# ScalarE copies the carries of the rank groups, and VectorE's product waits for that copy

## The diff under test

The carry copy from PSUM leaves VectorE's stream and goes to ScalarE's: that of group 0 ahead of everything else there, that of group g+1 at the head of what ScalarE does beside group g, so ahead of its cell copies. ScalarE waits for the ranks of the group; VectorE waits for the ranks and then for the carry's semaphore before its product. PE's waits are as they were.

```diff
--- before.py
+++ after.py
@@ -1880,7 +1880,7 @@
                         x_low(v, XAT[g - 2])
                     v.wait_ge(rank.sem, g + 1)
                     if CARRY[g][0]:
-                        v.tensor_copy(CAR[:, g % 2, :], PS[g % 2][:, (GT - 1) * NB:GT * NB]).then_inc(*car.inc())
+                        v.wait_ge(car.sem, CARRY[g][1])
                     v.tensor_tensor(PRD[g % 2], PS[g % 2][:, 0:GT * NB].rearrange("p (c b) -> p c b", b=NB),
                                     OH[g % 3][:, :, :], ALU.mult).then_inc(*prod.inc())
                     if i + 2 < w.groups:
@@ -2285,10 +2285,16 @@
             n = 4 if i < SG - 1 else 2
             s.copy(PC[:, i % 2, 0:n, 1, :], RT[:, 0:n, :]).then_inc(*part2.inc())
 
+        def carry_scalar(s, g):
+            if CARRY[g][0]:
+                s.wait_ge(rank.sem, g + 1)
+                s.copy(CAR[:, g % 2, :], PS[g % 2][:, (GT - 1) * NB:GT * NB]).then_inc(*car.inc())
+
         def sort_scalar(s):
             s.wait_ge(consts.sem, CONST_ALL)
             for i in range(3):
                 s.copy(RECA[i][:, :, 18:20], ONE[:, 0:1].unsqueeze(2).broadcast_to([P, 64, 2])).then_inc(*rec_made.inc())
+            carry_scalar(s, 0)
             records_scalar(s, WIN[0])
             for w in WIN:
                 if w.q == LAG:
@@ -2297,6 +2303,8 @@
                     s.wait_ge(flags.sem, 1)
                 for i in range(w.groups):
                     g = w.g0 + i
+                    if g + 1 < NG:
+                        carry_scalar(s, g + 1)
                     if i == 6 and w.q < 24:
                         records_scalar(s, WIN[w.q + 1])
                     if g in XAT:
```

## The computation

```
src_h = h[src] @ W_msg.T + b_msg
emb = edge_embed[edge_type]
messages = segment_sum(src_h + emb, dst, N)
h_new = gru_cell(messages, h)
x = layernorm(x + h_new)
# three layers on the edges with src and dst exchanged
src = x[ei[1]]
h = x[src] + ee            # the later two: concat([x[src], ee])
agg = segment_sum(h, ei[0], N)
h = relu(batchnorm(agg @ w1 + b1)) @ w2 + b2
```

## Where the time went without the edit

| | before |
|---|---|
| time, median of three runs | 7911.89 us (7902.18 to 7933.97) |
| profiled execution, its own time | 7912.8 us |
| span of the profile | 7911.0 us |
| PE busy | 6066.3 us (77%) |
| VectorE busy | 3489.0 us (44%) |
| ScalarE busy | 1469.9 us (19%) |
| GpSimd busy | 4788.3 us (61%) |
| carry copy on VectorE | 429 times, mean 255 ns |
| product with the one-hots on VectorE, between 600 and 2300 us | 275 times, mean 558 ns |

### One profiled run, no edit

One profiled execution on the slowest core, in us unless ns is written; L12 is line 12 of the kernel. 1 busy time (PEld: TensorE's weight loads), 2 busy tenths in 40 slices (PEclk: granted clock), 3 DMA queues, 4 the chain that ended last, 5 costly groups with the idle time before them and its releaser, 6 DMA issues. The chain is left out here.

```text
span 7911.0 us, 88724 instructions
## 1 busy us (share of the span) xinstructions
PE 6066.3 (77%) x28807; PEld 2868.6 (36%) x28807; DVE 3489.0 (44%) x14291; ACT 1469.9 (19%) x2862; POOL 4788.3 (61%) x4959
## 2 busy tenths in 40 slices
PE   3466666666666466666699899998888988888888
PEld 1133333333332233333344444444443444444443
DVE  6566666666665455555444444422122222222222
ACT  1133333333332112222222212210000000000000
POOL 6555555556555666666366666666666666666664
PEclk9988888888888677777799999999999999999999
DMA  6378777988888433333477777776767767666765
GB/s 219 75 183 197 179 188 184 208 189 202 195 200 192 123 96 100 102 103 101 147 224 231 219 219 229 231 236 209 213 207 214 214 209 240 208 207 200 210 206 167
DMA packets 1390704, 1478.16 MB, mean 187 GB/s; under 512 B 818695, under 2 KB 1131926, under 8 KB 1390246
## 3 DMA queue, kind: packets, MB, share of 16 engines
q1 hardware_dynamic: 1177750, 1123.36, 50.3%
q0 software_dynamic: 212496, 349.08, 17.2%
HBM read 1024.47 MB, written 280.48 MB: 165 GB/s over the span
## 5 line engine op out<-in xcount | busy, mean ns | idle before, releaser
L2782 POOL DMA_INDIRECT GL<-h_gathered,IDXA x2646 | 2568.5, 971 | 1508.3 <-issue 706.1
L2702 PE MATMUL ps<-MS,HP 128*128 128x512 bf16 (+1 forms) x11700 | 2824.9, 385 | 90.3 <-issue 69.5
L2749 POOL DMA_INDIRECT rec_q<-BIG x1563 | 1507.7, 965 | 1156.5 <-issue 464.0
L2702 PEld LDWEIGHTS ps<-MS,HP 128*128 128x128 bf16 x11700 | 1159.7, 101 | 1401.7 <-issue 324.6
L2487 PE MATMUL ps<-MT,XPS 128*128 128x512 bf16 x3822 | 1180.6, 423 | 10.0 <-ACT XT L2274 8.9
L2265 ACT CAST MT<-ps 128x512 bf16<-128x512 f32 x1274 | 713.4, 592 | 1646.9 <-PE ps L2473 771.2
L2764 POOL DMA_INDIRECT BIG<-x_parts,SRCq x739 | 707.1, 957 | 401.9 <-issue 197.9
L2473 PE MATMUL ps<-BIG 128*128 128x512 bf16 x1274 | 538.9, 423 | 515.0 <-issue 173.0
L2093 DVE TENSOR_REDUCE ROW<-ps 128x128 f32<-128x384 f32 x294 | 163.1, 555 | 1710.0 <-remote 850.8
L2672 PE MATMUL ps<-GL,SL 128*128 128x384 bf16 (+1 forms) x2646 | 614.1, 340 | 39.0 <-issue 38.5
L2487 PEld LDWEIGHTS ps<-MT,XPS 128*128 128x128 bf16 x3822 | 403.6, 106 | 506.0 <-issue 159.9
(11 more groups left out here) (225 smaller groups left out, 5076.8 us busy)
## 6 DMA issues: line engine op xcount, KB each, us to landing
MS<-counts SPq DMA_DIRECT2D x936, 512.0 KB
counts<-BIG SPq DMA_DIRECT2D x312, 512.0 KB
XPS<-x_parts SPq DMA_DIRECT2D x168, 384.0 KB
GL<-h_gathered,IDXA POOLq DMA_INDIRECT x2646
rec_q<-BIG POOLq DMA_INDIRECT x1563
rec_q<-BIG SPq DMA_DIRECT2D x44, 490.0 KB, 10.7
HTI<-h_cols SPq DMA_DIRECT2D x72, 256.0 KB
RECL<-rec_q SPq DMA_DIRECT2D x24, 520.0 KB
```

What stands on the lines that cost most here:

```text
L2702: got = t.matmul(bank[:, 0:w].rearrange("p (b c) -> p b c", c=P), HP[:, d, part, :], MS[:, i % MR, 0:x.nb, d % MB, :], start=d + part == 0 ...
L2749: g.indirect_dma_start(out=RAd, out_offset=bass.IndirectOffsetOnAxis(ap=POSI[:, c:c + 1], axis=0), in_=RECA[q % 3][:, c - a, :], in_offset ...
L2782: g.indirect_dma_start(out=GL[:, r % LR, i, 0:3 * P], out_offset=None, in_=HGd[lay], in_offset=bass.IndirectOffsetOnAxis(ap=IDXA[:, a + i: ...
```

## Measured

Change in run time: +0.39%.

| | before | changed |
|---|---|---|
| median, in 20 runs each | 7910.02 us (7891.11 to 7933.97) | 7938.65 us (7921.55 to 7955.36) |
| ratio to the kernel before | 1 | 1.0039, 95% interval 1.003 to 1.0048 |
| span of the profile | 7911.0 us | 7946.9 us |
| VectorE busy | 3489.0 us | 3416.0 us |
| ScalarE busy | 1469.9 us | 1551.9 us |

A forecast was written before the change was run, and what follows sets the result against it. It took no engine as full in the sort, with pauses given and VectorE's start counting in some groups. 33 us gained against 33 lost, much of the loss hidden, left some 20 us: 7890 us, range 7830 to 7990.

The forecast's parts named there:

- 0.17 us a group to gain: In the sort, removing VectorE's carry copy shortens its path by 0.17 us a group, at most 429 x 0.17 = 73 us.
- 33 us of gain for the groups without a pause: Sort groups where VectorE was not idle before the copy gain 0.17 us each: 195 x 0.17 = 33 us.
- the hop: Where VectorE idled before the copy, the product now follows ScalarE's copy and a semaphore: 0.14 us later, 234 groups, 33 us lost.
- PE gets the carry no later than before: In the sort, PE was to receive the carry, now from ScalarE, no later than before; no loss was entered.
- hidden behind the long pauses: Behind long sort pauses both engines wait for the same event, hiding much of the 33 us loss; some 20 us gain left.
- The other side: In-order ScalarE holds the carry behind cell copies; 93 pauses costing 1 us more each give about 8000 us; over 0.5% slower: 0.28.

## Review

### Why the prediction was wrong

**The main cause.** The forecast was 7890 us, some 20 us faster than before; the kernel became 31 us slower. With the carry copy on ScalarE it took 1.0039 of the time before (1.003 to 1.0048), because VectorE's product, which used to start 0.20 us after the ranks, starts 0.54 us after them (the mean of the 196 groups in which VectorE stood idle, summing to 105 us against 39). A kernel that left VectorE's own carry copy in place and made only the product wait for a small ScalarE copy took 1.0052 (1.0033 to 1.0072), 42 us more, with 46 us of later starts. The same ScalarE copy with nobody waiting cost 1.0011 (0.9997 to 1.0025), 9 us. So the wait alone costs some 33 us, and the load on ScalarE is not the main cause, though up to 20 us of it are not excluded.

**That VectorE has 0.17 us a group to gain, 73 us at most: right in size, wrong in worth.** Busy time fell by 73 us. But in about half of the groups, those in which VectorE did not stand idle before the copy, this time was hardly on the path. With VectorE's copy made twice in the kernel before, which loads VectorE with the same 73 us, the cost was 35 us (22 to 49), and the later starts after the ranks in 188 groups alone make 31. I had entered 33 us of gain for the groups without a pause; the doubled copy puts their worth nearer to nothing. In the other groups the copy did count, and exactly there the change put a longer wait in its place.

**That the hop costs 0.14 us in a group with a pause: this is the step that failed.** It was worked out from 0.31 us between VectorE's copy and PE's matmul behind it, less the 0.17, and gave 33 us of loss. Two things were left out of the sum. In the plain case the product comes at 0.37 us and not at 0.34: ScalarE's copy takes 0.24 us, and VectorE has a second wait of 0.07 us. And ScalarE works in order: in 41 of 196 groups the product came 0.6 to 3 us after the ranks, with a median of 1.14 us, and in 39 of the 41 the ranks' signal found ScalarE in a cell copy. This queue was named as the way to slower, but stood in the sum at nothing. It also undoes the forecast's premise that PE gets the carry no later than before: in these groups ScalarE's carry copy began 0.78 us after the signal (median), where VectorE had begun it after 0.02. The mean is 0.54 - 0.20 = 0.34 us, more than twice the 0.14; 196 x 0.34 = 66 us against the 33 entered.

**That much of the loss would be hidden behind the long pauses, since both engines wait for the same event: wrong.** The forecast gain of 20 us rested on this alone, since the two terms of the sum, 33 us gained and 33 lost, cancel. When that event comes, VectorE is what PE's next work waits for. In the pause near 1508 us PE's next cell matmul follows VectorE's one-hots. The chain in the changed kernel:

```profile
1509.48 1.64 DVE L1865 TENSOR_SCALAR BIG<-I,BIG 128x516 bf16<-128x516 f16 x4
...
1510.05 0.57 PE L2481 MATMUL ps<-BIG 128*128 128x512 bf16 x1 [2.20 <-DVE BIG L1865]
```

PE is idle 2.20 us for one-hots that come behind the product that was released at 1507.56. The same matmul in the kernel before, whose product started at 1508.24:

```profile
1510.73 0.59 PE L2473 MATMUL ps<-BIG 128*128 128x512 bf16 x1 [1.83 <-DVE BIG L1865]
```

It starts 2.69 us after the ranks' signal at 1508.04; in the changed kernel it is 2.86 us after the signal at 1507.19. So it is over the whole sort, in the groups in which VectorE had stood idle for over 3 us and PE for over 1 us before that matmul: the median is 2.69 us in 101 groups before and 2.86 us in 97 after. The 0.17 us of the plain case are passed on whole, and in the sum most of the delays are: with VectorE's copy kept, 46 us of delays came with 33 us of time beyond that of the load alone.

**The other side, named as the strongest way to slower, was the right mechanism with too high a price.** It was that the carry stands behind ScalarE's cell copies and that each of 93 pauses costs 1 us, for 8000 us. The queue was there, in 41 groups, and adds some 33 us to the delays, not 93. A kernel that put the carry ahead of the last two cell copies took the queue away (199 of 212 delays at 0.37 us) and was no faster, 1.0063 against 1.0056 for the changed kernel beside it, while PE's wait for cell copies rose from 100 to 259 us between 600 and 2300 us. How much of the loss is the queue and how much the plain hop stays open. By the delays, 0.17 us x 196 = 33 us are plain and the other 33 are queue.

**What does not close.** 66 us of later starts, less up to 40 us of saved time in the groups without a pause, leave 26 to 66 us. The changed kernel measured 31 us (24 to 38) on one chip and 45 us (29 to 61) on another. The first asks for most of the saved time to count, and the doubled copy for little of it. The worth of VectorE's time in the groups without a pause is thus not settled.

### What to carry to other kernels

When a small operation moves to an idle engine and its old engine must then wait for it, ask first in how many rounds the old engine stands idle before it: there the operation was already behind the signal, and the move replaces 0.17 us by a copy, a signal, a second wait and whatever the other engine is in the midst of. Busy time saved in the remaining rounds is worth only what the path through those rounds asks for; doubling the operation in the old kernel measures it before anything is moved. An engine that is 35% busy is not one that answers at once: here one request in five met it in a queue.

### What the runs showed of the hardware

PE's signals can come in a burst, long after the matmuls in the trace. In the kernel before, the rank matmul stands at 1502.03 us, but its semaphore rose at 1508.04, and within the next 0.34 us eight more signals of PE's cell matmuls arrived, which the trace has spread over 3 us. The pauses that the profile lays to "remote" near this moment are waits for these late signals. What held them, or whether PE itself ran later than its records say, no run here shows. Transposes that land at the same time, as at 1508.02, do not explain them in general: over 142 long pauses of the kernel before, a transpose's signal lay within 0.3 us of the rank signal in 8%, and in 6% of moments drawn at random. (The trace holds only part of the transposes' signals.)

ScalarE's copy of 98 columns from PSUM took 0.25 us in the mean, about VectorE's 0.256. A copy of one or eight columns from SBUF took 0.20, and one of 64 columns from SBUF 0.34. The Trainium skill (ScalarE: Activation LUTs, section What ACT_TABLE_LOAD costs) gives 186 ns and 0.833 ns for each element for an ACTIVATE with immediate scale and bias; an estimate from that page for 98 columns is 0.27 us. The trace nearly agrees, with 0.25 us for this copy, and the measured value decides.
